# One core, 32 attention jobs in a software pipeline: the next job's x turned at unit 1, q and k projected at units 3 and 4, VectorE's rest behind the sixth maximum

## The chip, the cores and the metric

The kernel runs on one core of a Trainium2 chip. The metric is the device time of one execution in microseconds, lower is better. The core's engines are named as in the profile: PE is TensorE (PEld its weight loads), DVE is VectorE, ACT is ScalarE, POOL is GpSimd, SP issues most DMAs. Each has its own instruction queue and works through it in order; semaphores hold one engine until another has come far enough.

## The reference

Two post-norm layers over 16 sequences of 256 tokens and 128 features, all in float32. Layer 0 is causal attention with 16 heads of 8 features; layer 1 is a layer norm, full attention and a mixture of eight experts, each token going to one.

```python
# layer 0
scores = einsum('bhqd,bhkd->bhqk', x @ Wq, x @ Wk) / sqrt(8); scores = where(causal, -inf, scores)
x = _layernorm(x + softmax(scores) @ (x @ Wv) @ Wo + bo)
# layer 1
hn = _layernorm(x, ln1_g, ln1_b)
q, k, v = hn @ wq + bq, hn @ wk + bk, hn @ wv + bv
x = x + softmax(q k^T / sqrt(8)) v @ wo + bo
hn2 = _layernorm(x, ln2_g, ln2_b); idx = argmax(hn2 @ gate_w + gate_b)
x1 = x + expert[idx](hn2)            # relu(hn2 @ w1[e] + b1[e]) @ w2[e] + b2[e]
out = _layernorm(x1)
```

## The kernel before

A job is one sequence in one layer: jobs 0 to 15 are layer 0, jobs 16 to 31 layer 1. A slot `n` is one step of a pipeline, from -4 to 33, and every engine runs the same list of slots, each with its own part. In slot `n` job `n` has its exponentials taken and multiplied with v, job `n+1` and `n+2` have the maxima of their scores taken, job `n+4` has its x turned and q and k projected, and job `n-1` is projected out, added to its input and normalised. Slots 18 to 33 also route layer 1's tokens. When all slots are done, 39 tiles of tokens go through the experts.

A slot has two halves (`hf` 0 and 1, eight heads each), and a half has units `u` from 0 to 7. A job of layer 0 has work in six of them, a job of layer 1 in all eight (`UNITS = (6, 8)`). A unit is one 128x512 bank of scores. TensorE writes a group for the maximum (`ps_max`, L484, L491 the causal mask) and, interleaved, one for the exponential (`ps_exp`, L522). Each kind has two banks, so that TensorE's group `u` waits until VectorE's `reduce_unit` (L949) and ScalarE's `exp_unit` (L784) are done with unit `u-2`. In layer 0 GpSimd masks each unit's probabilities (`mask_unit`, L1278) before TensorE multiplies them with v (`probs_v`, L553), units 0 to 2 in unit 5 of the same half and the others in unit 1 of the next.

The work around the change is the preparation of job `n+4` in the second half. Its steps hang on each other through the one bank `ps_x`:

- `turn_x` on PE (L593, two transposes) in unit 2, waits for x from DRAM (layer 1: for GpSimd's `xhat`) and for the previous job's rest;
- `copy_xT` on ACT (L809 or L811) in unit 2;
- `score_qk` on PE (L601), q in unit 4 and k in unit 5, behind the unit's groups and its `probs_v`;
- `first_qk` on ACT (L821, or L824 twice), q and k rounded to bf16, in unit 5 behind the exponential;
- `rest_qk` on DVE (L958, or L962 twice), what the rounding left, in unit 6 behind that unit's maximum, if there is one;
- `second_qk` on ACT (L832), the rest rounded, in unit 6;
- `third_qk` on GpSimd (L1303) in unit 1 of the next slot, then the store to DRAM and the loads as operands.

The maxima go another way to TensorE: `split_max` on GpSimd (L1291 to L1297, four small steps) in unit 0 of a half, `turn_max` on PE (L566) in unit 2 while `n < 16` and in unit 3 afterwards, `copy_max` on ACT (L799), and a DMA into the operands. In unit 5 of a second half GpSimd also runs `deviation_of_normed` (L1328 to L1336, four steps) for a job of layer 0, behind the sixth mask, and VectorE runs `scale_o` (L999) and, for a job of layer 0, `normalise_y` (L1041). GpSimd's next work is the split of the next slot's unit 0.

Where an engine's steps share a unit, the order of the `if` lines below is the order in its queue.

Of the kernel before, what the change touches and what calls it, by code (L numbers as in the profile page):

```python
# [102 lines left out]
def is_job(k):  # L103
    return 0 <= k < JOBS


def seq_postln_kernel(nc, x, Wq, Wk, Wv, Wo, bo, ln1_g, ln1_b, ln2_g, ln2_b, wq, bq, wk, bk, wv, bv,
                      wo, bo1, gate_w, gate_b, w1, b1, w2, b2, out):
    with ExitStack() as ctx:
# [341 lines left out]
        def _(pe):  # L451
# [211 lines left out]
            def step(i, par, n, hf):  # L663
                k = n + max_half(hf)[0]
                for u in range(8):
                    scored = is_job(k) and u < UNITS[layer_of(k)]
                    raised = is_job(n) and u < UNITS[layer_of(n)]
                    if scored:
                        max_wait(i, par, n, hf, u)
                    if raised:  # L670
                        exp_wait(i, par, n, hf, u)
                    for a in range(6):
                        if scored and a < max_parts(layer_of(k), u):
                            max_matmul(i, par, n, hf, u, a)
                        if raised and a < exp_parts(layer_of(n), u):
                            exp_matmul(i, par, n, hf, u, a)

                    late = (n, 0) if hf == 1 else (n - 1, 1)
                    if is_job(late[0]) and u == 1:
                        for g in (2, 3):  # L680
                            probs_v(i, par, n, late[0] - n, late[1], g)
                    if is_job(n) and u < UNITS[layer_of(n)]:
                        if u == 5:
                            for g in (0, 1):
                                probs_v(i, par, n, 0, hf, g)
                    if u == 2 and hf == 1 and is_job(n + 4):
                        turn_x(i, par, n)
                    if u == MAX_TURN[n < B] and is_job(n + 1):
                        turn_max(i, par, n, 1, hf)
                    if u == 2 and hf == 0 and is_job(n - 1):  # L690
                        turn_o(i, par, n, -1, 1)
                    if u == MAX_TURN[n < B] + 1:
                        if hf == 0 and is_job(n + 1):
                            score_v(i, par, n)
                    if u == 3:
                        if hf == 1 and is_job(n):
                            turn_o(i, par, n, 0, 0)
                    if u == 4 and hf == 0 and is_job(n - 2) and layer_of(n - 2) == 1:
                        turn_hn(i, par, n)
                    if u == LATE_O[n <= B] and hf == 0 and is_job(n - 1):  # L700
                        turn_oo(i, par, n)
                    if u == LATE_O[n <= B] + 1 and hf == 0 and is_job(n - 1):
                        project(i, par, n)
                    if u in (4, 5) and hf == 1 and is_job(n + 4):
                        score_qk(i, par, n, u - 4)
                    if u == 6 and hf == 0 and is_job(n - 2) and layer_of(n - 2) == 1:
                        gate(i, par, n)
                    if u == 0 and hf == 0 and is_job(n - 3) and layer_of(n - 3) == 1:
                        rank(i, par, n)
# [66 lines left out]
        def _(act):  # L776
# [57 lines left out]
            def copy_acc(i, par, n, d, hf):  # L834
                k = n + d
                job = 2 * i + par + d
                act.wait_ge(pv_done, 2 * job + hf + 1)
                if k >= 1:
                    act.wait_ge(o_turned, 2 * job - 2 + hf + 1)
                nc.scalar.activation(oT[:, hf], ps_acc[hf][:, 0:S], ACT.Copy).then_inc(acc_copied, 1)  # L840
# [14 lines left out]
            def step(i, par, n, hf):  # L855
                for u in range(8):
                    if is_job(n) and u < UNITS[layer_of(n)]:
                        exp_unit(i, par, n, hf, u)
                    if u == 4 and 0 <= n < E // 2:
                        load_expert(2 * n + hf)  # L860
                    if u == 2 and hf == 1 and is_job(n + 4):
                        copy_xT(i, par, n)
                    if u == MAX_TURN[n < B] and is_job(n + 1):
                        copy_max(i, par, n, 1, hf)
                    if u == 1:
                        if hf == 0 and is_job(n - 1):
                            copy_acc(i, par, n, -1, 1)
                        if hf == 1 and is_job(n):
                            copy_acc(i, par, n, 0, 0)
                    if u == LATE_O[n <= B] and hf == 0 and is_job(n - 1):  # L870
                        copy_ooT(i, par, n)
                    if u == 5 and hf == 0 and is_job(n - 2) and layer_of(n - 2) == 1:
                        copy_hnT(i, par, n)
                    if u == 5 and hf == 1 and is_job(n + 4):
                        first_qk(i, par, n)
                    if u == 6 and hf == 1 and is_job(n + 4):
                        second_qk(i, par, n)
# [53 lines left out]
        def _(dve):  # L931
# [190 lines left out]
            def step(i, par, n, hf):  # L1122

                routed = is_job(n - 2) and layer_of(n - 2) == 1
                for u in range(8):
# [13 lines left out]
                    else:  # L1139
# [7 lines left out]
                            invert_denominators(i, par, n, 0, 0)  # L1147
                        if u == 5 and is_job(n):
                            scale_o(i, par, n, 0, 0)
                        if u == 5 and is_job(n - 1) and layer_of(n - 1) == 0:  # L1150
                            normalise_y(i, par, n)
                        if u == 6 and is_job(n + 4):
                            rest_qk(i, par, n)
                        if u < 4 and routed:
                            route(i, par, n, u + 1)
                        if u == 4 and n == JOBS:
# [382 lines left out]
```

## Time and profile before

| | |
|---|---|
| device time, median of 3 runs | 701.51 us (697.69 to 705.75) |
| the profiled execution | 696.18 us, of which 694.3 us are its span |
| PE busy | 574.8 us (83%) |
| DVE busy | 485.5 us (70%) |
| POOL busy | 436.1 us (63%) |
| ACT busy | 413.8 us (60%) |
| mean granted TensorE clock | 0.959 of 2.4 GHz |
| chain that ended last, by engine | PE 70%, DVE 11%, issue 7%, ACT 5%, POOL 4% |

Busy is the time in which an engine had an instruction under way, as a share of the span. The chain follows the work that ended last back from step to step, so its shares say which engine's work or waits set the end. The slots fill about the first 590 us of the span, the experts the rest.

### The profile page before, as it was taken

What the parts mean: (1) busy time and instruction counts of PE and PEld (TensorE: products, weight loads), DVE (VectorE), ACT (ScalarE), POOL (GpSimd) and SP (SyncE); (2) the same over time, 40 slices, a digit from 0 to 9 for tenths busy, and PEclk for the clock granted to TensorE, in tenths of its full rate; (3) what the DMA queues carried; (4) which work ended last, traced back from release to release, by engine and by line L of the source; (5) the groups of instructions that cost most, each with busy time, mean ns of one, the idle gap of its engine ahead of it and who ended that gap; (6) DMA issues with size and microseconds to landing.
All of it is one profiled execution on the core that took longest, in us unless ns stands there. A gap on an engine that the chain in (4) does not pass through costs nothing.

```text
span 694.3 us, 18832 instructions
## 1 busy us (share of the span) xinstructions
PE 574.8 (83%) x6008; PEld 339.3 (49%) x6009; DVE 485.5 (70%) x1368; ACT 413.8 (60%) x974; POOL 436.1 (63%) x958
## 2 busy tenths in 40 slices
PE   3699999998999999797888888888888883599992
PEld 1355555555555554343443343343433341599992
DVE  4355777777777776977788887887888825277672
ACT  2125666666666665666666666666676671377772
POOL 7025777777777886734565666666665575177774
PEclk9999999999999998989999999999999996699997
DMA  4635797465454453634344444444443001433320
GB/s 121 123 79 133 162 183 164 96 122 115 104 126 94 95 119 85 112 83 93 83 93 89 103 101 101 101 102 102 101 87 79 26 25 55 131 90 91 93 68 12
DMA packets 76627, 68.49 MB, mean 99 GB/s; under 512 B 10724, under 2 KB 67703, under 8 KB 76544
## 3 DMA queue, kind: packets, MB, share of 16 engines
q1 hardware_dynamic: 67632, 55.79, 37.8%
q10 hardware_dynamic: 5952, 4.73, 2.8%
q0 software_dynamic: 2960, 6.91, 2.7%
q8 instruction: 47, 0.77, 0.5%
q14 instruction: 36, 0.29, 0.2%
HBM read 44.36 MB, written 22.71 MB: 97 GB/s over the span
## 4 chain that ended last, share of the span: by engine, by line
PE 70%; DVE 11%; issue 7%; ACT 5%; POOL 4%; DMA 2%; SPq 1%; DVEq 0%; POOLq 0%
PE ps_acc L553 15%; PE ps_max L484 14%; DVE negmax L949 7%; PE ps_max L491 6%; PE ps_x L601 6%; PE ps_max L746 4%; PE ps_acc L611 3%; PE ps_mv L574 3%; PE ps_acc L625 3%; PE ps_acc L758 3%; PE ps_exp L522 2%; DVE rest L962 2%; PE ps_exp L746 2%; PE ps_acc L618 2%; PE ps_mv L758 2%
## 5 line engine op out<-in xcount | busy, mean ns | idle before, releaser
L949 DVE TENSOR_REDUCE negmax<-ps_max 128x2 f32<-128x512 f32 (+1 forms) x448 | 302.5, 683 | 125.1 <-PE ps_max L491 69.3
L784 ACT ACTIVATE probs<-ps_exp 128x512 f32<-128x512 f32 x448 | 258.7, 594 | 97.1 <-PE ps_exp L522 90.0
L484 PE MATMUL ps_max<-qk_ops 61*128 61x256 bf16 (+1 forms) x1024 | 176.9, 270 | 67.1 <-DVE negmax L949 39.9
L522 PE MATMUL ps_exp<-qk_ops 64*128 64x256 bf16 (+1 forms) x1024 | 168.0, 266 | 2.1 <-ACT probs L784 1.7
L484 PEld LDWEIGHTS ps_max<-qk_ops 61*128 61x128 bf16 x1024 | 64.3, 97 | 153.4 <-issue 79.0
L553 PE MATMUL ps_acc<-probs,v_aug 128*32 128x256 f32 (+1 forms) x2048 | 128.3, 369 | 0.2 <-ACT probs L784 0.2
L1278 POOL TENSOR_SCALAR_AFFINE_SELECT probs<-probs 128x256 f32<-128x256 f32 (+1 forms) x192 | 90.4, 482 | 51.7 <-ACT probs L784 50.7
L553 PEld LDWEIGHTS ps_acc<-probs,v_aug 128*32 128x32 f32 x2048 | 54.5, 111 | 53.3 <-issue 23.5
L491 PE MATMUL ps_max<-causal_g,shifted_b 64*128 64x256 bf16 (+2 forms) x384 | 80.1, 291 | 0.0
L522 PEld LDWEIGHTS ps_exp<-qk_ops 64*128 64x128 bf16 x1024 | 62.8, 95 | 7.0 <-ACT probs L784 5.4
L1291 POOL CAST m_parts<-negmax 128x16 bf16<-128x16 f32 x64 | 12.6, 196 | 79.5 <-DVE negmax L949 79.4
L1474 POOL DMA_INDIRECT out_dram<-zout,tokens x39 | 39.5, 1012 | 18.7 <-issue 13.1
L601 PE MATMUL ps_x<-xT,w_in 128*128 128x256 f32 x128 | 48.2, 464 | 0.9 <-ACT xT L809 0.9
L1378 POOL DMA_INDIRECT rows_dram<-rows,slot_u x32 | 33.1, 1036 | 22.2 <-DVE slot_u L1111 16.6
L491 PEld LDWEIGHTS ps_max<-causal_g,shifted_b 64*128 64x128 bf16 x384 | 36.8, 102 | 4.6
L1303 POOL TENSOR_TENSOR parts<-rest,parts 128x512 bf16<-128x512 f32 x32 | 37.0, 1156 | 2.9 <-ACT parts L832 2.9
L840 ACT ACTIVATE oT<-ps_acc 128x256 f32<-128x256 f32 x64 | 24.6, 384 | 21.1 <-PE ps_acc L553 21.1
L832 ACT ACTIVATE parts<-rest 128x512 bf16<-128x512 f32 x32 | 20.1, 629 | 23.7 <-DVE rest L958 13.6
L746 PE MATMUL ps_max<-tT,wt 128*128 128x128 f32 x208 | 30.3, 292 | 1.5 <-issue 1.1
L611 PE MATMUL ps_acc<-ident,oT 128*128 128x128 f32 x128 | 29.0, 310 | 2.7 <-ACT oT L840 2.7
L902 ACT ACTIVATE midT<-ps_max,wt 128x128 f32<-128x128 f32 x104 | 29.5, 367 | 2.7 <-PE ps_max L746 2.0
L601 PEld LDWEIGHTS ps_x<-xT,w_in 128*128 128x128 f32 x128 | 21.0, 204 | 20.1 <-issue 18.0
(144 smaller groups left out, 950.1 us busy)
## 6 DMA issues: line engine op xcount, KB each, us to landing
parts_dram<-parts SPq DMA_DIRECT2D x32, 384.0 KB, 3.4
qk_ops<-parts_dram SPq DMA_DIRECT2D x64, 192.0 KB
qk_ops<-parts_dram SPq DMA_DIRECT2D x64, 128.0 KB
trow<-rows_dram SPq DMA_DIRECT2D x39, 130.0 KB, 2.0
qk_ops<-parts_dram SPq DMA_DIRECT2D x64, 64.0 KB
x_dram<-yn SPq DMA_DIRECT2D x16, 129.0 KB, 6.1
xin<-x_dram SPq DMA_DIRECT2D x16, 129.0 KB, 2.4
xin<-in_L_attn_x_dram SPq DMA_DIRECT2D x16, 128.0 KB, 2.8
```

The lines of the kernel that those rows point to most:

```text
L484: last = nc.tensor.matmul(bank[:, a * nk:(a + 1) * nk], q_ops[at:at + MAX_ROWS, r, h, blk * P:(blk + 1) * P], k_ops[at:at + MAX_ROWS, r, h ...
L491: last = nc.tensor.matmul(cols, shifted_b[at:at + ROWS_G, (1 - lo) * ROWS_G:(1 - lo) * ROWS_G + P], mask, start=False, stop=(a == n_parts ...
L522: last = nc.tensor.matmul(bank[:, w * nq:(w + 1) * nq], k_ops[at:end, r, h, kb * P:(kb + 1) * P], q_ops[at:end, r, h, q0:S], start=(w == 0 ...
L553: last = nc.tensor.matmul(ps_acc[hf][32 * w:32 * w + 32, q0:S], v_aug[:, p, kb, h, :], rhs, start=(g == 0), stop=(g == 3), skip_group_chec ...
L601: last = nc.tensor.matmul(ps_x[:, t * S:(t + 1) * S], w_in[:, layer_of(k), t], xT[:, k % AHEAD], start=True, stop=True, skip_group_check=True)
L611: last = nc.tensor.transpose(ps_acc[hf][:, blk * P:(blk + 1) * P], oT[:, hf, blk * P:(blk + 1) * P], ident[:])
L746: last = nc.tensor.matmul(bank[:, c * P:(c + 1) * P], wt[:, t % 3, c * P:(c + 1) * P], tT[:, t % 3], start=True, stop=True, skip_group_che ...
L784: nc.scalar.activation(probs[:, hf, u], ps_exp[u % 2][:], ACT.Exp, scale=SCALE).then_inc(exp_done, 1)
L949: nc.vector.tensor_reduce(dst, src, AX.X, ALU.max, negate=True).then_inc(max_reduced, 1)
L1278: nc.gpsimd.affine_select(out=v, in_=v, compare_op=ALU.is_ge, fill=zero_fill, base=0, pattern=pattern, channel_multiplier=-1).then_inc(mas ...
L1303: nc.gpsimd.tensor_tensor(parts[:, p, 2:4], rest[:], parts[:, p, 1:5:3], ALU.subtract).then_inc(qk_split, 1)
L1474: nc.gpsimd.indirect_dma_start(out=out_rows, out_offset=bass.IndirectOffsetOnAxis(ap=tokens[:, t % 6], axis=0), in_=zout[:, r], in_offset= ...
```

## The change

The turning of x and its copy move from unit 2 to unit 1 of the second half, the two projections from units 4 and 5 to units 3 and 4, the first copy of q and k from unit 5 to unit 4. The rest moves from unit 6 to unit 5, behind `scale_o` and ahead of `normalise_y`. The second copy stays in unit 6, and so does everything on GpSimd and SP.

```diff
 # TensorE
-                    if u == 2 and hf == 1 and is_job(n + 4):
+                    if u == 1 and hf == 1 and is_job(n + 4):
                         turn_x(i, par, n)
...
-                    if u in (4, 5) and hf == 1 and is_job(n + 4):
-                        score_qk(i, par, n, u - 4)
+                    if u in (3, 4) and hf == 1 and is_job(n + 4):
+                        score_qk(i, par, n, u - 3)
 # ScalarE
-                    if u == 2 and hf == 1 and is_job(n + 4):
-                        copy_xT(i, par, n)
...
                         if hf == 1 and is_job(n):
                             copy_acc(i, par, n, 0, 0)
+                        if hf == 1 and is_job(n + 4):
+                            copy_xT(i, par, n)
...
-                    if u == 5 and hf == 1 and is_job(n + 4):
+                    if u == 4 and hf == 1 and is_job(n + 4):
                         first_qk(i, par, n)
 # VectorE
                         if u == 5 and is_job(n):
                             scale_o(i, par, n, 0, 0)
+                        if u == 5 and is_job(n + 4):
+                            rest_qk(i, par, n)
                         if u == 5 and is_job(n - 1) and layer_of(n - 1) == 0:
                             normalise_y(i, par, n)
-                        if u == 6 and is_job(n + 4):
-                            rest_qk(i, par, n)
```

ScalarE's queue in the second half of a slot of layer 0, from the copy of the attention's sum (`oT`) to the first two exponentials of the next slot, before:

```order
L840 ACTIVATE oT<-ps_acc 128x256
L784 ACTIVATE probs<-ps_exp 128x512
L809 ACTIVATE xT<-ps_x 128x256
L799 ACTIVATE m_rows<-ps_mv 48x128
L784 ACTIVATE probs<-ps_exp 128x512 x3
L821 ACTIVATE parts<-ps_x 128x2x256
L832 ACTIVATE parts<-rest 128x2x256
L784 ACTIVATE probs<-ps_exp 128x512 x2
```

The same place after the change:

```order
L840 ACTIVATE oT<-ps_acc 128x256
L809 ACTIVATE xT<-ps_x 128x256
L784 ACTIVATE probs<-ps_exp 128x512
L799 ACTIVATE m_rows<-ps_mv 48x128
L784 ACTIVATE probs<-ps_exp 128x512 x2
L821 ACTIVATE parts<-ps_x 128x2x256
L784 ACTIVATE probs<-ps_exp 128x512
L832 ACTIVATE parts<-rest 128x2x256
L784 ACTIVATE probs<-ps_exp 128x512 x2
```

The first copy (L821) has moved ahead of the half's last exponential; the second (L832) still stands between that one and the next slot's first two.

The same stretch of ScalarE's queue in a slot of layer 1, from `oT` to the next slot's first two exponentials, before:

```order
L840 ACTIVATE oT<-ps_acc 128x256
L784 ACTIVATE probs<-ps_exp 128x512
L811 ACTIVATE xT<-ps_x,ln 128x256
L784 ACTIVATE probs<-ps_exp 128x512
L799 ACTIVATE m_rows<-ps_mv 48x128
L784 ACTIVATE probs<-ps_exp 128x512 x2
L824 ACTIVATE parts<-ps_x,bqk 128x256 x2
L784 ACTIVATE probs<-ps_exp 128x512
L832 ACTIVATE parts<-rest 128x2x256
L784 ACTIVATE probs<-ps_exp 128x512 x3
```

And after the change:

```order
L840 ACTIVATE oT<-ps_acc 128x256
L811 ACTIVATE xT<-ps_x,ln 128x256
L784 ACTIVATE probs<-ps_exp 128x512 x2
L799 ACTIVATE m_rows<-ps_mv 48x128
L784 ACTIVATE probs<-ps_exp 128x512
L824 ACTIVATE parts<-ps_x,bqk 128x256 x2
L784 ACTIVATE probs<-ps_exp 128x512 x2
L832 ACTIVATE parts<-rest 128x2x256
L784 ACTIVATE probs<-ps_exp 128x512 x3
```

One exponential more, the sixth, now stands between the first copy and the second; the eighth is the first of the last row's three, as before.

VectorE's queue in the second half of a slot of layer 0, from the fifth maximum to the next slot's first three, before:

```order
L949 TENSOR_REDUCE negmax<-ps_max 128x4
L990 RECIPROCAL rden<-ps_acc 128x16
L949 TENSOR_REDUCE negmax<-ps_max 128x4
L999 TENSOR_TENSOR o<-ps_acc,rden 128x2x64
L1041 TENSOR_SCALAR yn<-y,mv_y,rstd_y 128x128 x2
L958 TENSOR_TENSOR rest<-ps_x,parts 128x512
L949 TENSOR_REDUCE negmax<-ps_max 128x2 x3
```

And after the change:

```order
L949 TENSOR_REDUCE negmax<-ps_max 128x4
L990 RECIPROCAL rden<-ps_acc 128x16
L949 TENSOR_REDUCE negmax<-ps_max 128x4
L999 TENSOR_TENSOR o<-ps_acc,rden 128x2x64
L958 TENSOR_TENSOR rest<-ps_x,parts 128x512
L1041 TENSOR_SCALAR yn<-y,mv_y,rstd_y 128x128 x2
L949 TENSOR_REDUCE negmax<-ps_max 128x2 x3
```

Rest and the normalising have changed places. In layer 1, where there is no normalising, rest moves from behind the seventh maximum to ahead of it.

## Rows read from the trace of the kernel before

**Rows 1.** List of waits: engine, line, releaser: us in total, times, longest us.

```profile
PE ps_max L484 <- DVE negmax L949: 39.9, 50, 1.4
```

**Rows 2.** Timeline, layer 0's turn: start us, us, engine, line, operation, [idle before <-releaser].

```profile
139.95 0.70 PE L601 MATMUL ps_x<-xT,w_in 128*128 128x256 f32 x2
140.59 0.28 PE L484 MATMUL ps_max<-qk_ops 61*128 61x256 bf16 x1
140.69 0.60 ACT L821 ACTIVATE parts<-ps_x 128x512 bf16<-128x512 f32 x1 [1.14 <-PE ps_x L601]
141.32 0.69 DVE L958 TENSOR_TENSOR rest<-ps_x,parts 128x512 f32<-128x512 f32 x1 [0.64 <-ACT parts L821]
142.04 0.63 ACT L832 ACTIVATE parts<-rest 128x512 bf16<-128x512 f32 x1 [0.76 <-DVE rest L958]
142.58 1.06 ACT L784 ACTIVATE probs<-ps_exp 128x512 f32<-128x512 f32 x2
143.30 0.27 PE L484 MATMUL ps_max<-qk_ops 61*128 61x256 bf16 x1 [0.98 <-DVE negmax L949]
143.78 0.23 PE L566 MATMUL ps_mv<-ident_b,m_parts 128*48 128x128 bf16 x1
```

**Rows 3.** Timeline of the same slot, ahead of the turn, all engines.

```profile
138.52 0.23 PE L484 MATMUL ps_max<-qk_ops 61*128 61x128 bf16 x1
138.96 0.60 ACT L784 ACTIVATE probs<-ps_exp 128x512 f32<-128x512 f32 x1 [0.70 <-PE ps_exp L522]
139.28 0.69 DVE L949 TENSOR_REDUCE negmax<-ps_max 128x4 f32<-128x512 f32 x1 [0.43 <-PE ps_max L491]
139.29 0.99 POOL L1278 TENSOR_SCALAR_AFFINE_SELECT probs<-probs 128x256 f32<-128x256 f32 x2
140.08 0.60 DVE L1041 TENSOR_SCALAR yn<-y,mv_y,rstd_y 128x128 f32<-128x128 f32 x2
140.25 0.22 POOL L1328 TENSOR_TENSOR again_y<-mv_y,rstd_y 128x2 f32<-128x2 f32 x1
142.63 0.22 POOL L1297 TENSOR_TENSOR m_parts<-m_rest,m_parts 128x16 bf16<-128x16 f32 x1
```

**Rows 4.** Timeline, layer 1's turn, TensorE, then ScalarE, then VectorE.

```profile
381.03 0.28 PE L484 MATMUL ps_max<-qk_ops 61*128 61x256 bf16 x1
382.35 0.70 PE L601 MATMUL ps_x<-xT,w_in 128*128 128x256 f32 x2
384.55 0.27 PE L484 MATMUL ps_max<-qk_ops 61*128 61x256 bf16 x1 [0.96 <-ACT probs L784]
386.18 0.27 PE L484 MATMUL ps_max<-qk_ops 61*128 61x256 bf16 x1 [0.91 <-DVE negmax L949]
383.08 0.84 ACT L824 ACTIVATE parts<-ps_x,bqk 128x256 bf16<-128x256 f32 x2 [1.00 <-PE ps_x L601]
383.81 0.60 ACT L784 ACTIVATE probs<-ps_exp 128x512 f32<-128x512 f32 x1
384.92 0.63 ACT L832 ACTIVATE parts<-rest 128x512 bf16<-128x512 f32 x1 [0.51 <-DVE rest L962]
385.45 1.77 ACT L784 ACTIVATE probs<-ps_exp 128x512 f32<-128x512 f32 x3
383.41 0.69 DVE L949 TENSOR_REDUCE negmax<-ps_max 128x2 f32<-128x512 f32 x1 [1.00 <-PE ps_max L484]
384.01 0.87 DVE L962 SCALAR_TENSOR_TENSOR rest<-ps_x,bqk,parts 128x256 f32<-128x256 f32 x2
```

**Rows 5.** Timeline, first half of a layer 1 slot: VectorE beside GpSimd.

```profile
387.20 1.16 DVE L1104 TENSOR_TENSOR at<-at,onehot_b 128x16 f32<-128x16 f32 x1
387.17 1.16 POOL L1303 TENSOR_TENSOR parts<-rest,parts 128x512 bf16<-128x512 f32 x1
```

**Rows 6.** Slot-long stretches: us, busy by engine (x), granted clock, DMA share, GB/s.

```profile
365.98:384.92 18.94, 15.95 (x162) 7.46 (x160) 14.87 (x42) 12.27 (x27) 11.68 (x24) 0.91 0.43 93
384.92:402.76 17.84, 14.66 (x162) 7.18 (x160) 14.70 (x42) 12.23 (x27) 11.70 (x24) 1.00 0.46 99
```

## What the change will do: the prediction

> **What bounds the kernel now.** I read the list of waits first, then the timeline of one slot of each layer, engine by engine, and last the table of stretches for the slots' lengths. A slot is one job's step of the pipeline. Slots 0 to 15 raise layer 0 (six units a half), slots 16 to 31 layer 1 (eight). The list of waits shows TensorE held 50 times, 39.9 us in all, ahead of a maximum group [rows 1]: more than any other wait of TensorE. The timelines show where. TensorE works without a gap through the second half of a slot, and stops at the turn to the next one.
>
> In layer 0 the last thing ahead of the turn is the k projection at 139.95 [rows 2]. Four steps hang on it, one behind another: ScalarE's first copy of q and k at 140.69, VectorE's rest at 141.32, ScalarE's second copy at 142.04, and only then the next slot's first exponential at 142.58. The third group of the next slot reuses the bank that this exponential reads, and starts at 143.30 after an idle 0.98 us. The label names VectorE's maximum as what was waited for, but the first of that pair had ended before; the exponential's end (142.58 plus 0.6) is what fits. In layer 1 the same copies sit between the exponentials [rows 4]: TensorE waits 0.96 us for the seventh exponential (383.81, held by the first copy) and 0.91 us for the eighth (385.45, held by the second copy, which waits for the rest). So this chain costs about 1 us a slot in layer 0, 1.9 us in layer 1.
>
> **The change, part by part.** No instruction is added or removed, and no DMA issue moves. Of every job's turn, two projections, two copies and rest, all but the second copy are issued earlier in the slot. The second copy keeps its place on ScalarE. Slots -4 to 27 hold such a set; 28 to 31 are untouched.
>
> *Layer 1, slots 16 to 27.* TensorE now does both projections ahead of the sixth group. So the second starts where that group started, 381.03 instead of 382.35: 1.32 us earlier [rows 4]. The first copy begins 0.73 us behind it (383.08 less 382.35), at 381.76, and holds ScalarE 0.73 us (to 383.81 in the row): the sixth exponential starts at 382.49. It is about 1 us later than before, yet nothing waits for it until the eighth group, which now comes at 383.2, just as it ends. The seventh exponential is no longer behind the copy and starts when its scores are there, about 383.45; the second copy follows at 383.94 instead of 384.92, the eighth exponential at 384.48 instead of 385.45. On VectorE the sixth maximum comes at about 382.10 (its group is 0.64 us later), the reading of o at 382.70, rest at 382.90 for 0.87 us, so the seventh maximum moves from 383.41 to about 383.7. TensorE's first group of the next slot waits for that and starts at about 384.47 (was 384.55); its second group waits for the eighth exponential and starts at 385.2 (was 386.18). What is late next: VectorE's place step meets GpSimd's third split less and does not bind; GpSimd's own chain (the split of the maxima) is not held by these steps, and this layer turns its result one unit later than layer 0. Gain 0.94 us a slot for eleven slots, 0.7 us for slot 16, where VectorE still has layer 0's normalising to do: 11.0 us.
>
> *Layer 0, slots 0 to 13.* Here an obstacle takes the place of the one removed. A projection costs TensorE 0.64 us (139.95 to 140.59 [rows 2]), and one more now stands ahead of the sixth group, so that moves from 138.52 to 139.16 [rows 3]. The first copy starts 0.10 us behind the group's issue (0.74 behind its projection, which begins 0.64 before the group) and takes 0.5 us of ScalarE, so the sixth exponential comes 0.60 us behind the group instead of 0.44: at 139.76, 0.8 us later than the row's 138.96. The VectorE chain comes out well: sixth maximum 0.64 later at 139.92, then 0.6 us, o for 0.2 us, rest at 140.72 (was 141.32), second copy and first exponential 0.6 us earlier, and the third group could start at 142.7. But GpSimd's mask of the sixth unit follows that exponential. It is the second of the pair at 139.29, started at 139.66 and now starts at 140.40, 0.74 later, and behind it in the same queue stand the four operations from 140.25 on and the split of the maxima, whose last ends at 142.85 and would now end at 143.59. TensorE's turn of these parts (143.78) stands directly behind the third group; it now comes at 143.69. So of 0.6 us only 0.09 us is left: TensorE waits 0.4 us ahead of the group and 0.5 us ahead of the turn. Slot 0 has no such four operations and keeps 0.6. Sum: 0.6 + 13 x 0.09 = 1.8 us.
>
> This 0.09 has bounds. If VectorE's normalising (now beside those small GpSimd operations, 140.08 before [rows 3]) and GpSimd hold each other up, the split comes later. The nearest row is VectorE's small multiplication at 387.20, which takes 1.16 us and ends with GpSimd's operation at 387.17 [rows 5]. Bounded from above by one full normalising, 0.3 us: a loss of 0.2 us a slot, 2.6 us over 13. From the other side nothing can be gained beyond 0.6 us a slot. I keep 0.09, since the row at 140.08 ran beside a mask and took only 0.60 us for two.
>
> The Trainium skill (SBUF — State Buffer, Who interferes with whom) says that an instruction of VectorE that needs the ports shared with GpSimd holds them, or is held, for a whole instruction. The trace's row at 387.20 agrees. By that rule the sum would be the one with the 0.2 us loss, 4 us worse.
>
> *Slots 14 and 15* (layer 0's six exponentials, eight maxima): rest now stands ahead of the seventh maximum, at most 0.8 us late (its time from 384.01 to the next row of its kind), of which the following wait swallows nearly all. I take nothing. *Slots -4 to -1*: the same order of work with other waits; nothing. In slots 0 to 3 ScalarE also issues two expert loads ahead of the first copy, in time in which it would wait for the projection.
>
> *TensorE's clock.* In layer 1 every third slot takes 18.94 us instead of 17.84, its mean granted clock 0.91 instead of 1.00 [rows 6]: a stretch at 1.2 instead of 2.4 GHz directly after the two waits of the turn. There are three such slots between 365.98 and 494.21. With one wait of 0.8 us left instead of 0.96 and 0.91, I expect these stretches to go: 3 x 1.1 = 3.3 us. That is the least certain term; its bounds are 0 and 3.3, and worse under the rival below.
>
> **Sum.** 11.0 + 1.8 + 3.3 = 16.1 us. The profiled execution took 696.18 us, so 680.1. The median of the runs shown is 701.51, 5.3 us higher than that execution, and they spread over 8 us; I carry the saving over unchanged: 685.4, rounded 685.
>
> **The rivals.**
> 1. *The clock stays as it is.* The low stretches follow their own rhythm and come elsewhere. For it: two longer ones stand in the slots between the layers. Then 12.8 us: 688.7.
> 2. *The shared ports bite in layer 0*, as bounded above: 16.1 less 3.8 is 12.3 us: 689.2; with the clock unchanged too, 692.5.
> 3. *GpSimd does not bind in layer 0*, because the mask starts sooner than I work out. Then 13 x 0.5 = 6.5 us more: 678.9. Against it: the mask can't precede its exponential.
> 4. *The projections do not set the turn.* The exponentials or maxima would be released no earlier and the time would stay 701. Against it: the four starts in a row [rows 2] each lie within 0.1 us of the end before.
> 5. *Slower: the clock falls in layer 0.* Today one wait of 0.98 us; then two, with only one group between. If that brings a stretch at the lower level to every slot, at 1.1 us each as in layer 1, it costs 14 us; at 1.9 us for longer ones 27 us, and with 12.8 us gained it ends at 716. It decides from about 0.9 us a slot on. Against it: the sum of TensorE's waits in a slot doesn't grow.
>
> **How the numbers follow.** Forecast 0.45; rival 1 0.22; rival 2 0.14; rival 3 0.08; rival 4 0.07; rival 5 0.04. The predicted time is the forecast's. The range from 678 to 692.5 takes in rivals 1 to 3 and both bounds of the port term; it leaves out rivals 4 and 5 and a little of the spread. One per cent, about what a measurement of this kernel can tell from no change, is 7 us: below 694.5 is faster. Forecast and rivals 1 to 3 lie there with 0.89, of which I give 0.03 to the spread of the runs. Faster 0.86, same 0.10, slower 0.04.
>
> **What the profile after would show.** Right: in layer 1 the eighth exponential no longer waits for a second copy, TensorE's wait ahead of the second group is under 0.1 us, the slot is 16.9 us long. In layer 0 rest directly behind o with no wait, TensorE's wait divided in two, the second ahead of the turn of the maxima's parts and released by GpSimd, and the slot within 0.1 of 14.88. No slot of layer 1 with a granted clock under 1. Wrong: layer 1 slots above 17.4, layer 0 slots at 14.3 or above 15.1, or low clock in slots that had none.

## The result, and the profile after

The changed kernel takes 668.55 us (median of 4 runs, 665.98 to 671.44) beside 700.86 us for the kernel before on the same chip (4 runs, 697.69 to 705.75). The ratio is 0.9534, with a 95% interval from 0.9466 to 0.9603: 4.7% faster, twice the forecast saving, and below the forecast range. The profiled execution took 668.63 us, of which 666.7 are its span; the one before had 694.3. So the two traces have 27.6 us between them, where the forecast worked out 16.1.

From the page of the changed kernel: busy time of the engines, granted TensorE clock in 40 slices, and the chain that ended last.

```profile
PE 560.6 (84%) x6008; PEld 335.8 (50%) x6009; DVE 479.0 (72%) x1368; ACT 415.0 (62%) x974; POOL 437.6 (66%) x958
PEclk9999999999999999879999999999999995799996
PE 66%; POOL 9%; ACT 8%; issue 6%; DVE 5%; DMA 2%; SPq 1%; POOLq 0%; DVEq 0%
```

VectorE's share of the chain fell from 11 to 5%, GpSimd's rose from 4 to 9%. TensorE has as many instructions as before, yet is busy 14.2 us less. Its waits, from the list of waits (us in total, times, longest):

```profile
PE ps_max L484 <- DVE negmax L949: 23.2, 38, 1.3
PE ps_max L484 <- ACT probs L784: 7.7, 26, 0.6
PE ps_mv L566 <- POOL m_parts L1297: 7.1, 15, 0.6
```

The wait of [rows 1] shrank by 16.7 us, and a new one stands ahead of the turn of the maxima's parts (L566), held by GpSimd's split. The timeline of layer 0's turn, the same slot as [rows 2, 3], ScalarE, VectorE, GpSimd and TensorE in order of start:

```profile
136.80 0.59 ACT L784 ACTIVATE probs<-ps_exp 128x512 f32<-128x512 f32 x1
136.92 1.18 POOL L1278 TENSOR_SCALAR_AFFINE_SELECT probs<-probs 128x256 f32<-128x256 f32 x2
137.64 0.28 PE L484 MATMUL ps_max<-qk_ops 61*128 61x256 bf16 x1
137.77 0.68 DVE L958 TENSOR_TENSOR rest<-ps_x,parts 128x512 f32<-128x512 f32 x1
138.36 0.60 DVE L1041 TENSOR_SCALAR yn<-y,mv_y,rstd_y 128x128 f32<-128x128 f32 x2
138.48 0.63 ACT L832 ACTIVATE parts<-rest 128x512 bf16<-128x512 f32 x1 [1.09 <-DVE rest L958]
139.02 1.07 ACT L784 ACTIVATE probs<-ps_exp 128x512 f32<-128x512 f32 x2
139.74 0.27 PE L484 MATMUL ps_max<-qk_ops 61*128 61x256 bf16 x1 [0.37 <-ACT probs L784]
140.43 0.22 POOL L1297 TENSOR_TENSOR m_parts<-m_rest,m_parts 128x16 bf16<-128x16 f32 x1
140.70 0.24 PE L566 MATMUL ps_mv<-ident_b,m_parts 128*48 128x128 bf16 x1 [0.42 <-POOL m_parts L1297]
```

Take the half's last maximum group as the mark: 137.64 here, 140.59 in [rows 2]. From it to the third group of the next slot it was 2.71 us and is now 2.10; to the turn L566 it was 3.19 and is now 3.06. GpSimd gives back all but 0.13 us of the 0.61.

Layer 1's turn, the slot that answers to [rows 4], ScalarE, VectorE, TensorE:

```profile
385.25 0.87 DVE L962 SCALAR_TENSOR_TENSOR rest<-ps_x,bqk,parts 128x256 f32<-128x256 f32 x2
385.34 0.28 PE L484 MATMUL ps_max<-qk_ops 61*128 61x256 bf16 x1
386.29 0.62 ACT L832 ACTIVATE parts<-rest 128x512 bf16<-128x512 f32 x1
386.81 0.27 PE L484 MATMUL ps_max<-qk_ops 61*128 61x256 bf16 x1 [0.82 <-DVE negmax L949]
387.55 0.27 PE L484 MATMUL ps_max<-qk_ops 61*128 61x256 bf16 x1 [0.15 <-ACT probs L784]
388.57 0.38 DVE L1104 TENSOR_TENSOR at<-at,onehot_b 128x16 f32<-128x16 f32 x1
```

The mark is 385.34 here; before it was 382.98:

```profile
382.98 0.28 PE L484 MATMUL ps_max<-qk_ops 61*128 61x256 bf16 x1
383.21 0.27 PE L484 MATMUL ps_max<-qk_ops 61*128 61x256 bf16 x1
```

The next slot's first two groups start 1.47 and 2.21 us behind the mark; before it was 1.57 and 3.20 (384.55 and 386.18). The turn is 0.99 us shorter. A whole slot of layer 1 (table of stretches, columns as in [rows 6]) takes 16.52 us instead of 17.84, at full clock:

```profile
390.14:406.66 16.52, 14.24 (x163) 7.17 (x161) 14.13 (x41) 12.22 (x26) 11.71 (x24) 1.00 0.50 106
```

**Where the 27.6 us are.** The first L566 of a slot is a good milestone. Of the kernel before, at the starts of slots 14, 16, 18 and 28:

```profile
263.71 0.24 PE L566 MATMUL ps_mv<-ident_b,m_parts 128*48 128x128 bf16 x1
297.97 0.30 PE L566 MATMUL ps_mv<-ident_b,m_parts 128*48 128x128 bf16 x1
334.15 0.24 PE L566 MATMUL ps_mv<-ident_b,m_parts 128*48 128x128 bf16 x1
515.90 0.24 PE L566 MATMUL ps_mv<-ident_b,m_parts 128*48 128x128 bf16 x1
```

The same four of the changed kernel:

```profile
257.69 0.24 PE L566 MATMUL ps_mv<-ident_b,m_parts 128*48 128x128 bf16 x1 [0.62 <-POOL m_parts L1297]
290.24 0.30 PE L566 MATMUL ps_mv<-ident_b,m_parts 128*48 128x128 bf16 x1
324.06 0.24 PE L566 MATMUL ps_mv<-ident_b,m_parts 128*48 128x128 bf16 x1
489.26 0.24 PE L566 MATMUL ps_mv<-ident_b,m_parts 128*48 128x128 bf16 x1
```

| stretch | saved, us | forecast, us |
|---|---|---|
| up to slot 14 | 6.02 | 1.8 |
| slots 14, 15 | 1.71 | 0 |
| slots 16, 17 | 2.36 | 1.64 |
| slots 18 to 27 | 16.55 | 9.4, and 3.3 for the clock |
| slot 28 to the end | 1.0 | 0 |

Slots 18 to 27 saved 10 x 1.32 us, and 3.3 for the three slots at lower clock, which are gone. A slot of layer 0 saved about 0.35 us (14.88 to 14.53), not 0.09. The first row also holds slot 0, which saved 1.35 us; some 0.56 us of that is no work of the change. TensorE starts this slot at a slower pace (sixteen of its products L553 take 1.51 us there and 0.86 later), though the table of stretches gives the slot a granted clock of 1.00, and it left this pace earlier in the changed kernel's trace. In two variants of the changed kernel (the deviation behind the split, `turn_o` in unit 2, below) it left it later, and slot 0 took 16.85 and 17.00 us instead of 15.78.

**The part that was not forecast.** The turns are as worked out; what is shorter beside them is TensorE's own run of work between them. In layer 0, from a slot's first L566 to the mark, TensorE has no wait in either trace. It needs 11.70 us for this stretch before (128.89 to 140.59) and 11.47 after (126.17 to 137.64): 0.23 us less for the same instructions. Nearly all of it, 0.20 us, lies at one place. Before, the turn of `oT` stands between two score groups, and the first projection too:

```profile
136.87 0.44 PE L611 MATMUL ps_acc<-ident,oT 128*128 128x128 f32 x2
137.23 0.23 PE L484 MATMUL ps_max<-qk_ops 61*128 61x128 bf16 x1
137.88 0.70 PE L601 MATMUL ps_x<-xT,w_in 128*128 128x256 f32 x2
```

After the change they stand side by side:

```profile
134.12 0.44 PE L611 MATMUL ps_acc<-ident,oT 128*128 128x128 f32 x2
134.39 0.60 PE L601 MATMUL ps_x<-xT,w_in 128*128 128x256 f32 x2
134.92 0.23 PE L484 MATMUL ps_max<-qk_ops 61*128 61x128 bf16 x1
```

From start to start the turn of `oT` took 0.36 us and takes 0.27; the projection took 0.64 (137.88 to 138.52, [rows 3]) and takes 0.53. These two pieces cost less next to each other than each between bf16 groups. Being float32 is not enough for that. Directly behind the float32 products L553, whose tile is 128\*32 in the row, a projection still took 0.64 us (139.95 to 140.59):

```profile
139.17 0.86 PE L553 MATMUL ps_acc<-probs,v_aug 128*32 128x256 f32 x16
```

L611 and L601 have float32 and the shape 128\*128 in common, so the shape can be what counts; no run here tells it from the other differences between the pieces. In layer 1 the same pair is adjacent at 382.25 and 382.53, and besides two units' score groups have come together (381.55, 381.77), since the x turn no longer stands between them: there TensorE needs 5.49 us from 379.85 to 385.34, where it took 5.82 from 377.16 to 382.98. That is 0.33 us, and 0.99 + 0.33 is the slot's 1.32.

### The profile page after: what moved, and what is told of

Read it like the earlier page. It is cut to its first block, busy times and chain, and to the rows that moved or that the text cites. A ratio compares the mean times of both kernels' runs of the same rounds, so it can differ in the third digit from the quotient of the medians.

```text
span 666.7 us, 18832 instructions
## 1 busy us (share of the span) xinstructions
PE 560.6 (84%) x6008; PEld 335.8 (50%) x6009; DVE 479.0 (72%) x1368; ACT 415.0 (62%) x974; POOL 437.6 (66%) x958
## 4 chain that ended last, share of the span: by engine, by line
PE 66%; POOL 9%; ACT 8%; issue 6%; DVE 5%; DMA 2%; SPq 1%; POOLq 0%; DVEq 0%
PE ps_max L484 13%; PE ps_acc L553 13%; PE ps_x L601 5%; PE ps_max L491 5%; PE ps_max L746 4%; PE ps_mv L574 3%; PE ps_acc L611 3%; PE ps_acc L758 3%; PE ps_acc L625 3%; ACT probs L784 3%; DVE negmax L949 3%; PE ps_exp L522 2%; PE ps_exp L746 2%; PE ps_acc L618 2%; PE ps_x L593 2%
## 5 line engine op out<-in xcount | busy, mean ns | idle before, releaser
L484 PE MATMUL ps_max<-qk_ops 61*128 61x256 bf16 (+1 forms) x1024 | 172.7, 268 | 46.9 <-DVE negmax L949 23.2
L522 PE MATMUL ps_exp<-qk_ops 64*128 64x256 bf16 (+1 forms) x1024 | 164.7, 264 | 2.1 <-ACT probs L784 1.7
L553 PE MATMUL ps_acc<-probs,v_aug 128*32 128x256 f32 (+1 forms) x2048 | 125.9, 364 | 0.2 <-ACT probs L784 0.2
L553 PEld LDWEIGHTS ps_acc<-probs,v_aug 128*32 128x32 f32 x2048 | 53.9, 110 | 51.9 <-issue 21.3
L491 PE MATMUL ps_max<-causal_g,shifted_b 64*128 64x256 bf16 (+2 forms) x384 | 78.6, 288 | 0.0
L601 PE MATMUL ps_x<-xT,w_in 128*128 128x256 f32 x128 | 45.3, 442 | 0.9 <-ACT xT L809 0.9
L832 ACT ACTIVATE parts<-rest 128x512 bf16<-128x512 f32 x32 | 20.1, 627 | 23.2 <-DVE rest L958 19.7
L611 PE MATMUL ps_acc<-ident,oT 128*128 128x128 f32 x128 | 28.5, 305 | 3.2 <-ACT oT L840 3.2
L1319 POOL TENSOR_SCALAR ve_y<-mv_y 128x2 f32<-128x2 f32 x32 | 7.5, 234 | 35.6 <-DVE mv_y L1031 35.6
```

What stands on the lines that cost most here:

```text
L484: last = nc.tensor.matmul(bank[:, a * nk:(a + 1) * nk], q_ops[at:at + MAX_ROWS, r, h, blk * P:(blk + 1) * P], k_ops[at:at + MAX_ROWS, r, h ...
L491: last = nc.tensor.matmul(cols, shifted_b[at:at + ROWS_G, (1 - lo) * ROWS_G:(1 - lo) * ROWS_G + P], mask, start=False, stop=(a == n_parts ...
L522: last = nc.tensor.matmul(bank[:, w * nq:(w + 1) * nq], k_ops[at:end, r, h, kb * P:(kb + 1) * P], q_ops[at:end, r, h, q0:S], start=(w == 0 ...
L553: last = nc.tensor.matmul(ps_acc[hf][32 * w:32 * w + 32, q0:S], v_aug[:, p, kb, h, :], rhs, start=(g == 0), stop=(g == 3), skip_group_chec ...
L601: last = nc.tensor.matmul(ps_x[:, t * S:(t + 1) * S], w_in[:, layer_of(k), t], xT[:, k % AHEAD], start=True, stop=True, skip_group_check=True)
L611: last = nc.tensor.transpose(ps_acc[hf][:, blk * P:(blk + 1) * P], oT[:, hf, blk * P:(blk + 1) * P], ident[:])
```

## The experiments

Seven kernels ran in two sets, with the kernel before beside each: 699.31 us (median of 19) beside the first four, 697.91 (13) beside the other three. Slots are lengths between first L566 starts, where the clock is full; the mean clock is that of the profiled execution.

| kernel | median, us | ratio and interval | slot, layer 0 / 1 | mean clock |
|---|---|---|---|---|
| before again | 698.28 | 1.0017 (0.9966 to 1.0069) | 14.88 / 17.84 | 0.954 |
| rest back to unit 6 | 694.14 | 0.9932 (0.9893 to 0.9971) | 14.65 / 17.50 | 0.938 |
| `turn_o` in unit 2 | 680.39 | 0.9719 (0.9635 to 0.9803) | 14.73 / 16.81 | 0.963 |
| deviation behind the split | 666.26 | 0.9519 (0.9433 to 0.9606) | 14.08 / 16.52 | 0.958 |
| layer 0 copy in unit 5 | 668.61 | 0.9575 (0.9503 to 0.9648) | 14.47 / 16.52 | 0.967 |
| before, deviation moved | 701.74 | 1.0061 (1.0016 to 1.0105) | 14.88 / 17.84 | 0.954 |
| combined | 656.48 | 0.9396 (0.9327 to 0.9465) | 13.93 / 16.14 | 0.966 |

**The kernel before, once more.** No edit.

> The kernel before, once more, to read the granted clock beside each time. In the traces the change saved 27.6 us, in the medians 32.3. Theory: executions of the kernel before differ by how many stretches at 1.2 GHz they hold; runs above 700 us then show a mean granted clock under the 0.959 of the profiled 696.18 us, each stretch costing the 1.1 us it costs in a slot of layer 1, or up to 2. Rival: the clock is the same in all of them and the spread is elsewhere (DMA, the experts).

Every slot from slot 1 on has the length of the first trace, to about 0.02 us, wherever the clock is full. The spans differ, 695.8 and 694.3, and so does the clock: 0.96 in layer 1 here and 0.98 in the first trace (table of stretches; first this trace, then the first one).

```profile
340.00:560.00 220.00, 183.02 (x1947) 87.66 (x1944) 177.15 (x502) 147.98 (x313) 137.25 (x276) 0.96 0.40 87
```

```profile
340.00:560.00 220.00, 181.94 (x1962) 87.83 (x1963) 176.59 (x502) 149.09 (x316) 139.73 (x281) 0.98 0.39 87
```

The ten executions of this run bear the theory out: the four above 700 us had mean clocks of 0.942 to 0.947, the six below 0.954 to 0.958. So do the 19 executions of the kernel before that ran beside these four kernels, from 693.06 us at 0.961 to 706.94 us at 0.938. Take as lost clock the span times what its mean clock lacks to 1. A straight line through the 19 gives 0.75 us of span for each microsecond of lost clock, and no execution lies more than 2.5 us from it; through the 13 beside the later kernels it gives 0.69, and 1.4 us. So the clock is what varies from one execution of this kernel to the next, and slot lengths at full clock are the better ruler. Why one execution gets more of the low clock than another stays open.

**Rest back in unit 6, the projections left early.** This separates the two halves of the change.

```diff
-                        if u == 5 and is_job(n + 4):
-                            rest_qk(i, par, n)
                         if u == 5 and is_job(n - 1) and layer_of(n - 1) == 0:
                             normalise_y(i, par, n)
+                        if u == 6 and is_job(n + 4):
+                            rest_qk(i, par, n)
```

> The changed kernel with VectorE's part alone undone: rest again in unit 6, behind the normalising (layer 0) or the seventh maximum (layer 1). Theory (in layer 0 GpSimd's split sets the turn, in layer 1 the eighth exponential behind the second copy does): layer 0 slots stay within 0.1 us of 14.53, layer 1 slots go from 16.52 to about 17.5, 12 of them, so 11 to 12 us more, 680, and up to 684 if the low-clock stretches come back. Rival (rest carries the gain in both layers): layer 0 slots return to 14.88 too, 5 us more on top, 685 to 689. Rival (the gain is the projections' place alone): no change, 668.5.

Measured 694.14, outside what was expected. Layer 1's slots came out as the theory had them (17.50). Layer 0's did not: at 14.65 they are 0.12 us longer than the changed kernel's, and TensorE waits 0.95 us ahead of the third group and not at all for GpSimd's split, so here it is rest that sets the turn of layer 0 too. With rest late, the second group of layer 1's slot waits as long as it did before the change [rows 4]:

```profile
403.96 0.63 ACT L832 ACTIVATE parts<-rest 128x512 bf16<-128x512 f32 x1 [0.88 <-DVE rest L962]
405.22 0.27 PE L484 MATMUL ps_max<-qk_ops 61*128 61x256 bf16 x1 [0.91 <-DVE negmax L949]
```

Yet the slots are shorter than before, by 0.23 us in layer 0 and 0.34 in layer 1: the two amounts by which TensorE's own work is shorter in the changed kernel. So early projections alone give the adjacency and nothing at the turn, and rest gives the turn. The slots account for about 0.23 x 14 + 0.34 x 12 = 7.3 us, and 5.2 were measured. The difference is the clock. Its mean in layer 1 is the lowest of all:

```profile
340.00:560.00 220.00, 183.34 (x1944) 89.91 (x1942) 169.54 (x501) 147.95 (x310) 135.78 (x274) 0.94 0.40 88
```

By [rows 6] a slot whose clock was 0.91 lost 18.94 x 0.09 = 1.7 us of full clock and became 1.1 us longer, so a lost microsecond costs about 0.65, near the 0.75 and 0.69 of the straight lines above. This execution, one of the slowest of its kernel, lost 698.5 x 0.062 = 43 us, the one before 694.3 x 0.041 = 28: 15 more, about 9.7 us. The sum 694.3 - 7.3 + 9.7 = 696.7 is an estimate, and the span was 698.5. For the medians the mean clocks were 0.947 and 0.952, some 3 us of lost clock between them, which at 0.75 takes 2.4 from the 7.3 and leaves 4.9 for the 5.2 measured.

**`turn_o` one unit earlier.** The changed kernel, with the pair L611 and L601 pulled apart again.

```diff
-                    if u == 3:
+                    if u == 2:
                         if hf == 1 and is_job(n):
                             turn_o(i, par, n, 0, 0)
```

> The changed kernel with TensorE's turning of the attention sum (turn_o of the second half) in unit 2 instead of unit 3, so that it no longer stands directly ahead of the first projection and, in layer 1, stands between the second and third units' groups, which the change had put together. Same work, no new wait. Theory (TensorE saves about 0.1 us wherever two pieces of the same tile shape follow each other): 0.2 us more a slot in layer 0, 0.3 in layer 1, 14 x 0.2 + 12 x 0.3 = 6.4 us, 675. Rival (TensorE's order is worth nothing, only the waits moved): 668.5 within 1 us.

The group of all projections (by line; count, us busy, mean ns) shows it. Of the changed kernel, and of this one:

```profile
L601 PE MATMUL ps_x<-xT,w_in 128*128 128x256 f32 x128 | 45.3, 442 | 0.9 <-ACT xT L809 0.9
```

```profile
L601 PE MATMUL ps_x<-xT,w_in 128*128 128x256 f32 x128 | 48.2, 464 | 0.9 <-ACT xT L809 0.9
```

The second is the kernel before's to the last digit (48.2 us, 464 ns). The slot grows by 0.20 us in layer 0 and 0.29 in layer 1, where `oT`'s turn now also keeps the two units' score groups apart, while the waits of the turn stay as after the change:

```profile
142.90 0.24 PE L566 MATMUL ps_mv<-ident_b,m_parts 128*48 128x128 bf16 x1 [0.42 <-POOL m_parts L1297]
157.63 0.24 PE L566 MATMUL ps_mv<-ident_b,m_parts 128*48 128x128 bf16 x1 [0.42 <-POOL m_parts L1297]
```

The adjacency is therefore shown by taking it away. The slots hold 0.20 x 14 + 0.29 x 12 = 6.3 us, as the theory had them; the median moved by 11.8 and ended above the 675 that was expected (one of its four executions took 675.28). The clock (0.963 after 0.967) would be some 2 us by the price above, and slot 0's slower start held 1.2 us more in this trace (17.00 for 15.78). About 2 us stay open.

**GpSimd's deviation behind the split.** The changed kernel; the four small steps that stood ahead of the split come after it.

```diff
 # GpSimd, u == 0
                             split_max(i, par, n, 1, hf)
+                        if hf == 0 and is_job(n - 2) and layer_of(n - 2) == 0:
+                            deviation_of_normed(i + (par - 1) // 2, (par - 1) % 2, n - 1)
...
-                    if u == 5 and hf == 1 and is_job(n - 1) and layer_of(n - 1) == 0:
-                        deviation_of_normed(i, par, n)
 # VectorE, y_mean_var
+                if is_job(n - 2) and layer_of(n - 2) == 0:
+                    hold(dve, x1_again, 3 * (job - 1) + 1)
```

> The changed kernel with GpSimd's four operations of deviation_of_normed moved from behind the sixth mask to behind the next slot's split of the maxima (the job's numbers are read one step later, VectorE's next mean waits for that). Theory (in layer 0 these 1.55 us stand between the sixth mask and the split that TensorE's turn waits for, 0.42 us a slot): the wait goes, layer 0 slots from 14.53 to about 14.1, 13 of them, 5.5 us less, 663. Rival (the split is not what holds TensorE; the wait passes to the exponential): 0.1 us a slot at most, 667 to 668.5.

The turn L566 no longer waits, and the third group ahead of it waits as before the edit:

```profile
139.54 0.27 PE L484 MATMUL ps_max<-qk_ops 61*128 61x256 bf16 x1 [0.37 <-ACT probs L784]
140.02 0.24 PE L566 MATMUL ps_mv<-ident_b,m_parts 128*48 128x128 bf16 x1
154.09 0.24 PE L566 MATMUL ps_mv<-ident_b,m_parts 128*48 128x128 bf16 x1
```

The slot falls by 0.45 us to 14.08, about the 0.42 of the wait. The total does not follow: the median is 2.3 us lower, with intervals that overlap. The two traces show where it went. Slots 1 to 13 took 5.8 us less, slot 0 with its slower start 1.1 more, and from the last job's first L566 to the end it is 150.8 us for 145.1. There the clock is low for longer, where the experts begin (0.69 against 0.80 of the changed kernel, over the same 60 us of the trace; this kernel first):

```profile
520.00:580.00 60.00, 38.38 (x293) 23.20 (x292) 21.97 (x101) 24.86 (x62) 25.03 (x45) 0.69 0.22 66
```

```profile
520.00:580.00 60.00, 36.76 (x330) 22.80 (x329) 26.05 (x111) 27.15 (x67) 28.23 (x52) 0.80 0.23 69
```

That is 6.6 us of clock lost, for the 5.7 us of time; why it lasts longer here wasn't tried. An execution of each with nearly the same clock shows the gain: 663.37 us at 0.968 beside 668.47 at 0.967.

**First copy in unit 5 for layer 0.** The changed kernel; ScalarE's first copy behind the sixth exponential again.

```diff
-                    if u == 4 and hf == 1 and is_job(n + 4):
+                    if u == (5 if n < B else 4) and hf == 1 and is_job(n + 4):
                         first_qk(i, par, n)
```

> The changed kernel with ScalarE's first copy of q and k behind the sixth exponential again (unit 5) in layer 0's slots, unit 4 in layer 1's. Theory (the sixth exponential starts the path over GpSimd that TensorE's turn waits for, and the copy ahead of it costs it 0.15 us): layer 0 slots from 14.53 to 14.4, 14 slots, 2 us less, 666.5; layer 1 unchanged at 16.52. Rival (the copies set layer 0's turn through rest): the copy comes 0.8 us later, slots lengthen to 14.6 or more, 670.

The mask comes earlier, but the slot wins only 0.06 us; the wait for the split falls from 0.42 to 0.35. One of GpSimd's small steps now takes longer, right behind the start of the normalising:

```profile
152.53 0.60 DVE L1041 TENSOR_SCALAR yn<-y,mv_y,rstd_y 128x128 f32<-128x128 f32 x2
152.63 0.32 POOL L1332 TENSOR_SCALAR again_y<-again_y 128x2 f32<-128x2 f32 x1
```

In the changed kernel L1332 took 0.22 or 0.23 us in 14 of 16 cases. Here it takes 0.30 to 0.32 in 11. That is 0.1 us of the 0.15 expected. It looks like the collision that the forecast bounded at 0.2 us a slot, but that is argued, not shown: in the changed kernel L1332 also ran beside the normalising (at 138.62, beside the row at 138.36) and took 0.22 us. There it started 0.26 us behind the normalising's start, here 0.10. The Trainium skill (SBUF — State Buffer, Who interferes with whom) has it that VectorE and GpSimd can hold each other up for a whole instruction through shared ports. The row at 152.63 could be such a hold; the one at 138.62 shows none.

**The kernel before, with GpSimd's deviation moved.** The edit of two experiments above, on the kernel before.

> The kernel before with GpSimd's deviation_of_normed moved behind the split, as in e4_rstd_behind_split. Theory (before the change the second copy sets the turn of layer 0, and the split is ready 0.9 us ahead of its use, so the path over GpSimd binds only once the change is made): layer 0 slots stay at 14.88, 699 us. Rival (GpSimd's chain bound before too): 0.4 us less a slot, 694.

```profile
143.34 0.24 PE L566 MATMUL ps_mv<-ident_b,m_parts 128*48 128x128 bf16 x1
158.23 0.24 PE L566 MATMUL ps_mv<-ident_b,m_parts 128*48 128x128 bf16 x1
```

The slot is 14.89 us, as it was. GpSimd's order is worth nothing before the change and 0.45 us a slot after it: the split became what binds because of the change. The median is 3.8 us above the kernel before; no slot at full clock is longer. The median clocks were 0.946 and 0.956, about 7 us of lost clock, which at 0.69 is 5 us and covers the difference.

**A combined version.** The changed kernel with the deviation moved as above, VectorE's rest ahead of `scale_o`, `scale_o` of layer 1 at the half's end, and the second copy in unit 7, so behind the seventh and eighth exponentials in layer 1.

```diff
-                        if u == 5 and is_job(n):
-                            scale_o(i, par, n, 0, 0)
                         if u == 5 and is_job(n + 4):
                             rest_qk(i, par, n)
+                        if u == (5 if n < B else 7) and is_job(n):
+                            scale_o(i, par, n, 0, 0)
...
-                    if u == 6 and hf == 1 and is_job(n + 4):
+                    if u == 7 and hf == 1 and is_job(n + 4):
                         second_qk(i, par, n)
```

> e4_rstd_behind_split and two moves for what is late next: rest directly behind the sixth maximum, ahead of scale_o (in layer 1 scale_o goes behind the eighth maximum), and the second copy in unit 7, in layer 1 behind the eighth exponential. Theory (in layer 0 the next slot's first exponential waits for the second copy, so 0.2 us less; in layer 1 the turn waits for the seventh maximum behind rest, then for the eighth exponential behind the second copy, 0.2 and 0.15 us): layer 0 slots from 14.08 to 13.9, layer 1 slots from 16.52 to 16.2, 6 us less than e4_rstd_behind_split, about 660. Rival (TensorE's own work fills the slots already): 666.

It takes 656.48 us (4 runs, 656.46 to 658.15), 6.0% below the kernel before and faster than the changed kernel too. The slots are near the forecast (13.93 and 16.14 us), and account for 14 x 0.15 + 12 x 0.38 = 6.7 us against the version with the deviation behind the split; the medians differ by 9.8, and that one had more of the low clock (median clocks 0.963 and 0.971). Only one wait is left in layer 1's turn. The second copy comes behind the eighth exponential, and the next slot's second group, which used to wait, starts at 394.19 without one:

```profile
393.63 0.27 PE L484 MATMUL ps_max<-qk_ops 61*128 61x256 bf16 x1 [0.63 <-DVE negmax L949]
393.79 0.63 ACT L832 ACTIVATE parts<-rest 128x512 bf16<-128x512 f32 x1
```

## Why the prediction missed

**What held.** The turn of layer 1 came out at 0.99 us saved where 0.94 stood; its first group starts 1.47 us behind the mark (forecast 1.49) and its second 2.21 (forecast 2.22). Layer 0's turn saved 0.13 where 0.09 stood. The third group could start 0.61 us earlier (forecast 0.6), and GpSimd's mask, small steps and split took it back through the wait that was named, ahead of L566, with 0.37 and 0.42 us for the forecast 0.4 and 0.5. The two experiments with GpSimd's deviation show that it was this queue that held L566. The low clock left slots 18 to 27, worth the 3.3 us forecast. Of the signs that the prediction named, four came out otherwise: the slots (16.52 us for 16.9, and 14.53 where 14.88 within 0.1 stood), the wait ahead of layer 1's second group (0.15 us, not under 0.1), slot 16, which still has a mean clock of 0.87, and the eighth exponential, which still starts directly behind the second copy (386.81 behind 386.29). That last one is what the prediction's own times say; what went is the copy's wait for rest.

**The step that failed** is the one that took TensorE's own work as unchanged: "no instruction is added or removed", and "a projection costs TensorE 0.64 us", wherever it stands. The terms 13 x 0.09 and 0.94 a slot were mis-sized by it. The slot saved 0.35 in layer 0 and 1.32 in layer 1, of which 0.23 and 0.33 are TensorE's own work between the waits, and of these 0.20 and 0.29 are shown to be its instructions' neighbours. Two experiments show this from both sides: rest back in unit 6 keeps 0.23 and 0.34, and `turn_o` in unit 2 takes 0.20 and 0.29 away. The neighbours could have been read before the run. The order of TensorE's queue after the change puts L601 directly behind L611, and the trace of before has distances of both kinds: a unit's group took 0.23 us from start to start where another unit's group followed (382.98 to 383.21) and 0.32 where float32 work followed (381.03 to 381.35). The forecast rested on the order of ScalarE and VectorE alone.

In the trace's sum: 13 slots of layer 0 at 0.23 are 3.0 us and 12 of layer 1 at 0.33 are 4.0, so 7 of the 11.5 us that the two spans have beyond the forecast. The turns gave about 1 us more than worked out, 0.04 and 0.05 us a slot. Another 0.8 came from slot 0, which saved 1.35 instead of 0.6, and 0.56 of that is its slower start, which ended earlier in this trace. And 1.7 came from slots 14 and 15, for which I took nothing. There the low clock lies at other places in the two traces, and I can't part it from the adjacency. The last microsecond, behind slot 28, wasn't followed.

**The step from the trace to the median** also failed. The saving was carried over unchanged, and the medians differ by 32.3 us, 4.7 more than the spans. The profiled execution of before was faster than its median (696.18 against 700.86), the one of after was at its median (668.63 against 668.55). The kernel before varied between 693 and 707 us in these runs, the kernels with the short turn (after, and the third, fourth, fifth and last experiment) by 1.7 to 7 us each, and the one with rest late by 11. The clocks of these executions show what differs: 0.938 to 0.961 in the 19 of the kernel before, 0.963 to 0.972 in the four of the changed kernel. The profiled execution of before had 0.959 where the median of the 19 is 0.952. That is 5 us of lost clock, or 3.8 us by the price of 0.75, most of the 4.7. So the trace that the forecast started from held less of the low clock than its kernel usually does, and the changed kernel has none of it in slots 18 to 27. That the long waits at the turn bring the low clock is argued from the kernels having them together, not shown.

**The rivals.** The clock did not stay; the ports cost nothing in layer 0, where the normalising still takes 0.60 us beside GpSimd; GpSimd did bind; the projections and rest together did set the turn; the clock did not fall in layer 0 (1.00 in slots 0 to 13). The sign was right. The time lay below the range because none of the cases allowed the work between the waits to change its length.

## What to carry to other kernels

When a step moves on TensorE, look up its new neighbours as well as its new place. Its price is the distance from its start to the next instruction's start, and here that distance depended on which piece stood beside it: some 0.1 us a piece, two or three times a slot, made about a quarter of the saving. When a wait at a turn is removed, look through every other queue that reaches the same point: GpSimd's order was worth nothing before the change and 0.45 us a slot after it. And compare slot lengths at full clock before totals, since totals of this kernel carry several microseconds of clock that differ from one execution to the next.

## What the runs showed of the hardware

- The same TensorE instructions cost less beside some neighbours than beside others: directly ahead of the projection the two float32 transposes of `oT` took 0.27 us instead of 0.36, and the projection behind them 0.53 instead of 0.64 (start to start). Behind the float32 products L553, of another shape, it took 0.64. The mean of all 128 projections fell from 464 to 442 ns, and went back to 464 when the pair was parted.
- In layer 1 two waits of TensorE of 0.96 and 0.91 us in a slot went with stretches at 1.2 instead of 2.4 GHz: a mean clock of 0.96 and 0.98 from 340 to 560 us in the two traces of the kernel before, and of 0.94 with rest back in unit 6, though its waits were no longer. With 0.82 and 0.15 us slots 18 to 27 had 1.00. In layer 0 of the kernel before one wait of 0.98 us in every slot left the clock at 1.00; with rest back in unit 6 and 0.95 us one slot of layer 0 had 0.81. What decides stays open.
- A microsecond of full clock lost cost the kernel before 0.75 and 0.69 us of time, in 19 and in 13 executions.
- GpSimd's small step of 0.22 us took 0.32 us when it started 0.10 us behind VectorE's normalising, and 0.22 when it started 0.26 us behind it; whether the shared ports do this is not shown. VectorE's small multiplication (L1104) took 0.38 us once it no longer ran beside GpSimd's third split, where it had taken 1.16 us [rows 5].
